# Which engine scales the centred tokens of a convolutional attention: GpSimd or VectorE

**Profiler page.** How to read it: one execution, slowest core, us unless ns; L and a number is a source line. 1 busy time by engine, 2 the same in 40 slices (tenths; PEclk the granted TensorE clock), 3 DMA queues, 4 the chain that set the end, 5 groups by cost and what they waited for, 6 DMA issues and landing times. The chain is left out here.

```text
span 2128.0 us, 52272 instructions
## 1 busy us (share of the span) xinstructions
PE 1718.2 (81%) x16077; PEld 1191.8 (56%) x16077; DVE 1546.5 (73%) x4552; ACT 1423.0 (67%) x3231; POOL 1425.9 (67%) x1538
## 2 busy tenths in 40 slices
PE   6999999799999467777745887887775599999973
PEld 3555555588877345555532454544444477777753
DVE  5888888578887656666644888888884588888854
ACT  5777777488888445555504989899874477777750
POOL 3556556358888747777771588888878377667665
PEclk9999999699999789999956999999986799999985
DMA  6100000221111256666561111211101577777738
GB/s 117 26 0 0 0 0 1 72 70 46 46 44 48 83 161 183 176 171 182 156 246 31 37 60 60 85 63 50 54 30 39 197 234 229 235 226 227 232 118 361
DMA packets 162928, 233.72 MB, mean 110 GB/s; under 512 B 60032, under 2 KB 122741, under 8 KB 155278
## 3 DMA queue, kind: packets, MB, share of 16 engines
q1 hardware_dynamic: 134382, 170.16, 26.8%
q0 software_dynamic: 26880, 52.27, 7.3%
q10 hardware_dynamic: 1440, 8.59, 1.0%
HBM read 155.37 MB, written 79.23 MB: 110 GB/s over the span
## 5 line engine op out<-in xcount | busy, mean ns | idle before, releaser
L2603 POOL DMA_INDIRECT expert_out<-moe_yr,moe_to x448 | 494.4, 1104 | 246.8 <-issue 124.0
L1154 POOL DMA_INDIRECT expert_rows<-d_row,d_pos x392 | 383.9, 979 | 105.6 <-issue 92.8
L2518 ACT ACTIVATE moe_ah<-moe_hps,moe_w 128x512 f32<-128x512 f32 (+1 forms) x336 | 230.4, 686 | 203.2 <-PE moe_hps L2468 197.5
L2559 DVE TENSOR_TENSOR moe_hl<-moe_ah,moe_hh 128x512 fp32r<-128x512 f32 (+1 forms) x336 | 236.0, 702 | 94.4 <-ACT moe_hh L2523 88.5
L1375 PE MATMUL scales_ptps<-ident,scales_pr 113*128 113x113 f32 x512 | 98.6, 293 | 102.1 <-DVE scales_sc L1483 51.0
L550 POOL TENSOR_TENSOR window_pr<-window_pr,window_rc 113x392 f32<-113x392 f32 x128 | 108.9, 851 | 107.4 <-DVE window_rc L494 107.4
L2466 PE MATMUL moe_hps<-moe_xh,moe_w 128*128 128x512 f32 (+1 forms) x336 | 137.9, 410 | 36.1 <-DMA moe_w<-moe_split 29.5
L1375 PEld LDWEIGHTS scales_ptps<-ident,scales_pr 113*128 113x128 f32 x512 | 60.3, 148 | 151.9 <-POOL scales_pr L1614 64.4
L2478 PE MATMUL moe_yps<-moe_hh,moe_w 128*128 128x512 f32 (+1 forms) x336 | 143.7, 428 | 0.9 <-DVE moe_hl L2559 0.9
L538 POOL TENSOR_TENSOR window_sc<-window_sc,window_mx 113x392 f32<-113x392 f32 x128 | 107.8, 842 | 49.6 <-DVE window_mx L468 48.5
L2468 PE MATMUL moe_hps<-moe_xh,moe_w 128*128 128x512 f32 (+1 forms) x336 | 133.9, 398 | 0.0
(11 more groups left out here) (283 smaller groups left out, 5062.3 us busy)
## 6 DMA issues: line engine op xcount, KB each, us to landing
moe_w<-moe_split SPq DMA_DIRECT2D x56, 1026.5 KB
moe_xb<-expert_rows SPq DMA_DIRECT2D x112, 264.0 KB, 3.1
moe_w<-moe_split SPq DMA_DIRECT2D x56, 449.5 KB
c_yy<-expert_out SPq DMA_DIRECT2D x28, 448.0 KB
final_yy<-expert_out SPq DMA_DIRECT2D x28, 448.0 KB
expert_out<-moe_yr,moe_to POOLq DMA_INDIRECT x448
X<-in_x SPq DMA_DIRECT2D x32, 196.0 KB, 2.8
expert_rows<-d_row,d_pos POOLq DMA_INDIRECT x392
```

What stands on the lines that cost most here:

```text
L1154: pool.indirect_dma_start(out=self.rows_dram, out_offset=bass.IndirectOffsetOnAxis(ap=self.pos[j][:, i, k:k + 1], axis=0), in_=self.row[j] ...
L2518: act.activation(ah[n % NH][0:P, :], hps[n % 3][0:P, :], func, bias=bias(b, k)[0:P]).then_inc(h_done, 1)
L2559: dve.tensor_tensor(hl[n % NH][0:P, :], ah[n % NH][0:P, :], hh[n % NH][0:P, :].bitcast(F32), ALU.subtract).then_inc(hl_done, 1)
L2603: pool.indirect_dma_start(out=y_dram, out_offset=bass.IndirectOffsetOnAxis(ap=to[j][:, t:t + 1], axis=0), in_=yr[j][:, t, :], in_offset=No ...
```

**Timings so far.**

| | before |
|---|---|
| time, median of 3 runs | 2124.78 us |
| the profiled execution's own time | 2129.76 us |
| its span | 2128.0 us |
| whole span: TensorE, VectorE, ScalarE, GpSimd busy | 81%, 73%, 67%, 67% |
| 540 to 620 us: TensorE, VectorE, ScalarE, GpSimd busy, of 80 us | 77.98, 66.50, 70.43, 66.96 us |
| 660 to 740 us: the same | 55.97, 53.37, 51.53, 63.68 us |

**Computes.**

```python
def _L1_conv_ref(x, gn_scale, gn_bias, wq, bq, wk, bk, wv, bv, wp, bp):
    ...
        mean = xr.mean(axis=(2, 3, 4), keepdims=True)
        var = xr.var(axis=(2, 3, 4), keepdims=True)
        xn = ((xr - mean) * jax.lax.rsqrt(var + EPS)).reshape(b, c, h, w)
    ...
    h_ = group_norm(x, gn_scale, gn_bias)
    q = conv1x1(h_, wq, bq).reshape(b, c, h * w)
    k = conv1x1(h_, wk, bk).reshape(b, c, h * w)
    v = conv1x1(h_, wv, bv).reshape(b, c, h * w)
    scores = jnp.einsum('bci,bcj->bij', q, k) * scale
    attn = jax.nn.softmax(scores, axis=-1)
    out = jnp.einsum('bij,bcj->bci', attn, v).reshape(b, c, h, w)
    out = conv1x1(out, wp, bp)
    return x + out
```

**Change tried.** The scaling of the centred tokens by `rs` is taken from GpSimd's list and put at the head of VectorE's. GpSimd did it in its step s for group s - 1; VectorE does it in its step s for group s - 4, ahead of the channel sums of group s. Operands, buffers and semaphores are the same.

```diff
+            def norm(g):
+                if not group(g):
+                    return
+                after(dve, v_mm, g - 3)
+                dve.wait_ge(rs_done, g + 1)
+                dve.tensor_tensor(xn[g % 4][:, :, 0:N], images(cen[g % 4][:, :]), rs[g % 4][:, :][:, :, None].to_broadcast([C, GI, N]),
+                                  ALU.mult).then_inc(xn_done, 1)
...
             for s in range(LAST):
                 if s == 4:
                     d.prepare(dve)
+                norm(s - 4)
                 sums(s)
...
-            def norm(g):
-                if not group(g):
-                    return
-                after(pool, v_mm, g - 3)
-                pool.wait_ge(rs_done, g + 1)
-                pool.tensor_tensor(xn[g % 4][:, :, 0:N], images(cen[g % 4][:, :]), rs[g % 4][:, :][:, :, None].to_broadcast([C, GI, N]),
-                                   ALU.mult).then_inc(xn_done, 1)
...
             for s in range(LAST):
-                norm(s - 1)
                 scatter(s - 10, 2)
                 probs(s - 4)
```

**Estimate beforehand.** It took GpSimd and TensorE as both full, with TensorE's floor of 8.99 us limiting the gain: 6 us from 21 steps plus 2 us from the drain, 8 us off 2124.8, or 2117 us, 8 times in 10 between 2107 and 2124.

**After the run.** Faster: a run takes 0.57% less time than it did.

With the normalization on VectorE the kernel took 2114.72 us (median of 8 runs, 2106.85 to 2121.03), beside 2126.18 us for the kernel before (8 runs): a ratio of 0.9943, 95% interval 0.9926 to 0.996. That is 11.5 us faster; the interval means 8.5 to 15.7 us. The profiled execution has a span of 2112.7 us.

What follows compares the result with a forecast made beforehand.

Steps and rivals of the forecast that it cites:

- the normalization's price: On GpSimd, in each step holding a normalization: its 842 ns operation is worth 9.28 - 8.49 = 0.79 us a step.
- TensorE's floor: TensorE's step without its wait for GpSimd's second softmax product: 8.99 us, so 0.29 us a step returns, about 6 us.
- a smaller backlog in the drain: After the groups: GpSimd, with half a microsecond of slack a step, enters the drain less behind, an estimated 2 us.
- VectorE's new operation: Ahead of VectorE's residual: about 552 ns, nearly all falling into its 0.48 us a step of idle time.

**Why the prediction was right, and which term was too small.**

The main cause of the 11.5 us: GpSimd's list of operations had been what set the step of the pipeline, 9.28 us, and the change took 0.79 us off it, so that TensorE's list of 8.84 us, longer than GpSimd's new one, sets the step now. A step is the distance between ScalarE's copies of the convolutional attention's values for one group and for the next; the 21 steps below are those from group 5 to group 26, in which groups and sends run together. Four runs bear on it from four sides. With the normalization left on GpSimd and its two softmax products left out, the step fell from 9.28 to the same 8.84 us and the time to 2110.35 us. With the normalization on VectorE and an operation of the same shape put back on GpSimd, the gain was gone: 9.44 us a step, 2131.79 us. That load put back without any wait of its own for another engine still gave 9.30 us a step and 2123.4 us, with no gap over 0.31 us on GpSimd, so a list of that length is enough without the wait for rs. In the kernel before that wait ended just as the list came to it, so a loop through it as long as the list isn't ruled out beside the list; and in the run without the wait VectorE was nearly full too, as GpSimd's operation held up one of its own. And with two of the four transposes in one of TensorE's operations left out of the kernel after, the step fell on to 8.62 us and the time to 2106.1 us, so TensorE is the bound that is left.

Point by point:

- The forecast named GpSimd as the engine that sets the step and put the normalization's price on it at 0.79 us, from a step with it (9.28) and one without (8.49). That held: with an operation of that shape put back on GpSimd without a wait, 8.49 + 0.79 = 9.28 us against 9.30 measured.
- It put TensorE's floor at 8.99 us, so that 0.29 us a step would come back, 6 us in all. This is the term that was mis-sized: the floor is 8.84 us, 0.44 us a step, and the 21 steps took 10.72 us less. The 0.29 us was the idle time that the profile gives TensorE's matmuls before the transposes that wait for GpSimd, one wait of 1.6 us included; the weight loads of the same instructions stood idle 10.1 us in the same 21 steps, 0.48 a step, or 0.42 without the longest, much nearer to what came back. Better still, the trace of before had a step in which GpSimd's sends had only begun, the first at 452.65 us: there two of ScalarE's copies lie 460.37 - 451.53 = 8.84 us apart. Of the 10.72 us, 21 x 0.44 = 9.2 us is the step; most of the rest is one single gap of 1.63 us between two of GpSimd's sends, in the trace of before, that made one step 10.62 us long. The trace of after has no such gap (0.79 us is its longest, 460 to 660 us). A list with slack can take one in, though, as the kernel before without the softmax products shows: there GpSimd has a gap of 1.64 us ahead of the send at 621.17 us, and the step around it stays 8.84 us.

The weight loads' wait in the kernel before, 460 to 660 us:

```profile
PEld d_sps_ps L2020 <- POOL d_pr L2231: 10.1, 21, 1.7
```

Its two copies by ScalarE (timeline):

```profile
451.53 0.58 ACT L2292 ACTIVATE d_vt<-d_vps_ps 113x512 f32<-113x512 f32 x1
...
460.37 0.58 ACT L2292 ACTIVATE d_vt<-d_vps_ps 113x512 f32<-113x512 f32 x1
```

Its long gap on GpSimd (timeline), and below it the one in the kernel before without the softmax products:

```profile
629.36 0.97 POOL L1154 DMA_INDIRECT expert_rows<-d_row,d_pos  x1 [1.63 <-issue]
```

```profile
621.17 0.97 POOL L1154 DMA_INDIRECT expert_rows<-d_row,d_pos  x1 [1.64 <-issue]
```

- It estimated 2 us, without a sum behind it, from a smaller backlog in the drain, the sends that are left when the groups run out. The traces show 1.75 us, but not there: from the last group's copy to the last send both kernels take 44.6 us. 1.31 us came in the step of GpSimd's last normalization and the one behind it (9.28 and 8.90 us before, 8.63 and 8.24 after), and 0.44 us in the last three steps. That the size came out near is luck.
- It held VectorE's new operation to be nearly free, since VectorE idled 0.48 us a step ahead of the residual. In the step it is: the 21 steps take 185.73 us both with the normalization on VectorE and with it on GpSimd, once GpSimd's list is short enough. It isn't free for GpSimd, though: in the kernel after with an operation of the same shape put back on GpSimd, a send that began during VectorE's normalization took 1.15 instead of 1.01 us, and this kernel was slower than the one before by 4.9 us (2131.79 beside 2126.9 us).
- It had no term for the start of the phase, where 1.95 us came in by ScalarE's first copy of the values. The phase begins at the same time (VectorE's first channel sums at 398.33 us before, 398.30 after). There the first normalization starts later, at 404.93 instead of 403.40 us, because VectorE first does the preparation of the routing; ScalarE's first copy of the keys is 0.86 us late. Then TensorE's granted clock rises from half to full speed (1.2 to 2.4 GHz) some 6.6 us earlier (worked out from the means of the stretches below), and the first copy of the values comes 1.95 us early; that the one makes the other is a reading of the two traces. The stretches below, of before and then of after, show the clock as the third number from the right (1.00 is full speed).

The kernel before, busy time by engine and granted clock:

```profile
414.00:416.00 2.00, 1.55 (x5) 0.96 (x4) 0.58 (x2) 1.67 (x5) 0.14 (x1) 0.50 0.62 186
416.00:418.00 2.00, 2.00 (x20) 1.70 (x19) 1.20 (x4) 1.12 (x2) 2.00 (x3) 0.50 0.00 0
420.00:422.00 2.00, 2.00 (x11) 1.80 (x11) 0.91 (x3) 1.25 (x5) 0.00 (x0) 0.66 0.67 171
```

The kernel after:

```profile
414.00:416.00 2.00, 1.45 (x6) 0.85 (x4) 1.05 (x3) 1.09 (x3) 0.00 (x0) 0.82 0.43 119
416.00:418.00 2.00, 2.00 (x22) 1.32 (x21) 1.71 (x6) 1.43 (x5) 0.76 (x2) 1.00 0.00 0
```

In both, TensorE had been busy in all of the 2 us from 412 to 414. Why the clock rose earlier after the change was not tried; it did so too in the kernel after without GpSimd's products (0.90 from 414 to 416 us) and without two transposes (1.00), and not in the kernel before without the products, whose first copy of the values came at 422.92 us, nor in the three runs of the kernel after with a load put back on GpSimd (0.50 from 414 to 416 us; first copies at 422.48 to 423.54 us).

Together, between the two traces: 6 us forecast and 10.7 found in the step, 2 forecast and 1.75 found where the groups end, nothing forecast and 1.95 found at the start. The forecast was a gain of 8 us, and the timed runs gained 11.5. The time itself, 2117 us forecast and 2114.72 us measured, lies nearer than the gains do, by luck: the forecast counted from 2124.78 us, and the kernel before took 2126.18 us in the median of eight runs.

**What to carry to other kernels.**

When an engine goes through its list with nothing but fixed gaps between its operations, the list is the step, and what an operation is worth is the distance to the next longest list, not its own length. Look for that next list in a stretch of the same trace where the full engine isn't yet loaded; it is a better floor than the step less the recorded waits. And price an operation on the full engine by the whole step with it and without it: a 0.36 us operation ahead of a send made GpSimd's step some 0.57 us longer, and 0.8 us with the send that VectorE's operation held up.

**What the runs showed of the hardware that was not expected.**

VectorE and GpSimd held one another up, in both directions, where an operation of VectorE's read two operands from on-chip SBUF. In the kernel after with a 128x392 operation put back on GpSimd that waits for no other engine, VectorE's comparison of 128x48 elements took 1389 ns in the mean (groups of instructions, 460 to 660 us), where it takes 207 ns in the kernel after. The one, and then the other:

```profile
L1072 DVE TENSOR_TENSOR d_pick<-iota,d_idx 128x48 f32<-128x48 f32 x21 | 29.2, 1389 | 0.7
```

```profile
L1072 DVE TENSOR_TENSOR d_pick<-iota,d_idx 128x48 f32<-128x48 f32 x23 | 4.8, 207 | 0.8
```

It ends just as GpSimd's operation does, in the merged timeline of the run with that operation:

```profile
587.86 1.54 DVE L1072 TENSOR_TENSOR d_pick<-iota,d_idx 128x48 f32<-128x48 f32 x1
588.46 0.86 POOL L2228 TENSOR_TENSOR d_spare_out<-d_spare_in,d_spare_by 128x392 f32<-128x392 f32 x1
```

The ends are 587.86 + 1.54 = 589.40 us and 588.46 + 0.86 = 589.32 us. The Trainium skill, in "SBUF — State Buffer", section Terms, says that the two engines arbitrate for a shared pair of ports, and that the one that loses waits for the other's whole instruction. The trace agrees in that the comparison ends with GpSimd's operation; that it had begun 0.60 us before it, during a send, and was not done by then stays open.

In the other direction, sends took longer where they began inside VectorE's normalization (1.15 us with an operation of 128x392 put back on GpSimd, 1.23 us with one of 128x98). In the run without a wait the normalization began 0.35 us into a send (583.52 after 583.17), and the send took its usual 1.01 us. Not every such meeting costs: in the kernel before, sends that began inside the comparison of 128x48 took their usual 0.96 us. What would follow from placing the normalization elsewhere in VectorE's list was not tried.
